# Fourth layer's attention: 64-query chunks of all eight heads, with head mixing and normalisation done by one matrix product

## The diff under test

A chunk becomes 64 queries by 8 heads by 256 keys: four tiles of 16 queries by 8 heads, which fill the 128 partitions. The value side is no longer widened. Instead a 128x128 matrix `wpost` holds the mixing weights between heads of the same query. GpSimd scales its rows by the reciprocals of the row sums (`mix3`, 128x512 a chunk), and the product of the unnormalised exponentials with it does transposition, mixing and normalisation at once: eight products where eight transposes were. ScalarE and VectorE copy the result into `at3`, which holds the mixed weights of a whole image, twice. The value product runs once per image, in two halves in two steps, with 256 queries as columns and 32 output partitions to each product; ScalarE copies the values into `vp3` for it. GpSimd makes the mixed queries in four pieces of 512 columns. The pipeline is up to eleven chunks long and was seven; `staged` runs two groups of eight chunks ahead of its loop where it ran one.

```diff
-        wpost = sb("wpost", [P, H2, C])
+        wpost = sb("wpost", [P, C])
...
-        pT3 = take([P, 2, 8, P])
-        oT3 = take([P, P])
+        mix3 = take([P, 2, 4, P])
+        vp3 = take([P, 2, 2, H2 // 2, 96])
+        oT3 = take([P, HW])
         take = in_arena(wdn.rearrange("p c e h -> p (c e h)"))
-        qx3 = take([P, 2, H2, HW])
-        vx3 = take([P, 2, 2, H2, C])
-
-        l3 = {n: l2[n] for n in L2_END} | {n: sem("l3_" + n) for n in ("qk", "cos", "turned", "sin", "rope", "qx", "vx", "t4")}
+
+        qx3 = take([P, 2, HW // QB, H2, QB])
+
+        at3 = take([P, 2, 2, H2, HW])
...
+        def mixed(kt, pc):
+
+            q = slice(4 * QB * (pc % 4), 4 * QB * (pc % 4) + 4 * QB)
+            return at3[:, pc // 4, kt, :, q].rearrange("p h (t q) -> p t h q", q=QB)
...
+            def l3_qx(b, u, j):
+
+                t = slice(4 * j, 4 * j + 4)
+                x = qk3[:, u, 4 * QB * j:4 * QB * j + 4 * QB].rearrange("p (t q) -> p t q", q=QB)
+                pool.tensor_tensor(qx3[:, u, t, :, :], x.unsqueeze(2).broadcast_to([P, 4, H2, QB]),
+                                   wpre[:, :].unsqueeze(1).unsqueeze(3).broadcast_to([P, 4, H2, QB]), ALU.mult).then_inc(l3["qx"], 1)
+
+            def l3_step(*at):
+                cur, prev = at[:2]
+                row_rs(1, row_tile(at[9]))
                 if prev is not None:
                     m, u = 8 * prev[0] + prev[1], prev[1] % 2
                     pool.wait_ge(l3["rc"], L2_END["rc"] + m + 1)
-                    pool.tensor_tensor(p3[:, u, :, :], p3[:, u, :, :], rc3[:, u, :].unsqueeze(2).broadcast_to([P, 4, HW]),
-                                       ALU.mult).then_inc(l3["norm"], 1)
+                    pool.tensor_tensor(mix3[:, u, :, :], wpost[:, :].unsqueeze(1).broadcast_to([P, 4, P]),
+                                       rc3[:, u, :].unsqueeze(2).broadcast_to([P, 4, P]), ALU.mult).then_inc(l3["norm"], 1)
...
-                    if not isinstance(b, int) or b + 1 < B:
-                        if s % 4 == 0:
-                            l3_h(b + 1, 1 - s // 4)
-                        if s % 4 == 2:
-                            l3_qx(b + 1, 1 - s // 4)
-
+                    more = not isinstance(b, int) or b + 1 < B
+                    if s % 4 < 2:
+                        l3_qx(b, s // 4, s % 4 + 2)
+                    if s % 4 == 0 and more:
+                        l3_h(b + 1, 1 - s // 4)
+                    if s % 4 == 2 and more:
+                        l3_rope(b + 1, 1 - s // 4)
+                    if s % 4 >= 2 and more:
+                        l3_qx(b + 1, 1 - s // 4, s % 4 - 2)
...
+            pool.memset(vp3[:, :, :, :, :], 0.0).then_inc(setup_pool, 1)
...
+            def l3_vs(b, u):
+                act.wait_ge(l3["v"], L2_END["v"] + b + 1)
+                if not isinstance(b, int) or b >= 2:
+                    act.wait_ge(l3["pv"], L2_END["pv"] + b - 1)
+                act.activation(vp3[:, u, :, :, :].rearrange("p t a (h x) -> p (t a h) x", x=48)[:, :, 0:D2],
+                               ps[:, 7, 0:HW].rearrange("p (x d) -> p x d", d=D2), ACT.Copy).then_inc(l3["vs"], 1)
...
                     act.wait_ge(l3["pT"], L2_END["pT"] + 8 * i + 4)
-                    if prev4 is not None:
-                        act.wait_ge(l3["pv"], L2_END["pv"] + i - 1)
-                    act.activation(pT3[:, pc % 2, 0:4, :].rearrange("p t q -> p (t q)"), ps[:, 4, :], ACT.Copy).then_inc(l3["pTs"], 1)
+                    if pc % 4 == 0 and not first(b, 2):
+                        act.wait_ge(l3["pv"], L2_END["pv"] + b - 1)
+                    act.activation(mixed(0, pc), ps[:, 4, :].rearrange("p (t h q) -> p t h q", h=H2, q=QB),
+                                   ACT.Copy).then_inc(l3["pTs"], 1)
...
-            by_chunks(act, 7, l3_step)
+            act.wait_ge(setup_pool, 4)
+            l3_vs(0, 0)
+            by_chunks(act, 11, l3_step)
...
-            def l3_vx(b, u):
-                dve.wait_ge(l3["v"], L2_END["v"] + b + 1)
-                if not isinstance(b, int) or b >= 2:
-                    dve.wait_ge(l3["pv"], L2_END["pv"] + 4 * b - 4)
-                for t in range(2):
-                    ins = dve.tensor_tensor(vx3[:, u, t, :, :], ps[:, 7, t * P:t * P + P].unsqueeze(1).broadcast_to([P, H2, C]),
-                                            wpost[:, :, :], ALU.mult)
-                ins.then_inc(l3["vx"], 1)
...
+                tile8 = row_tile(at[8])
+                if tile8 is not None and tile8[1] == 0:
+                    b = 2 * at[8][0] + at[8][1] // 4
+                    dve.wait_ge(l3["pv"], L2_END["pv"] + b + 1)
+                    dve.wait_ge(l3["proj"], L2_END["proj"] + tile8[0])
+                    dve.tensor_copy(oT3[:, :], ps[:, 6, 0:HW]).then_inc(l3["oTs"], 1)
...
                     dve.wait_ge(l3["pT"], L2_END["pT"] + 8 * i + 8)
-                    if prev4 is not None:
-                        dve.wait_ge(l3["pv"], L2_END["pv"] + i - 1)
-                    dve.tensor_copy(pT3[:, pc % 2, 4:8, :].rearrange("p t q -> p (t q)"), ps[:, 5, :]).then_inc(l3["pTd"], 1)
-                if odd4:
+                    if pc % 4 == 0 and not first(b, 2):
+                        dve.wait_ge(l3["pv"], L2_END["pv"] + b - 1)
+                    dve.tensor_copy(mixed(1, pc), ps[:, 5, :].rearrange("p (t h q) -> p t h q", h=H2, q=QB)).then_inc(l3["pTd"], 1)
...
+            def l3_pv(b, bu, x):
+
+                if x == 0:
+                    pe.wait_ge(l3["vs"], L2_END["vs"] + b + 1)
+                    pe.wait_ge(l3["pTs"], L2_END["pTs"] + 4 * b + 4)
+                    pe.wait_ge(l3["pTd"], L2_END["pTd"] + 4 * b + 4)
+                    if not first(b, 1):
+                        pe.wait_ge(l3["oTs"], L2_END["oTs"] + b)
+                for kt in range(2):
+                    for g in range(4):
+                        ins = pe.matmul(ps[32 * g:32 * g + 32, 6, 0:HW], vp3[:, bu, kt, g, 32 * x:32 * x + 32],
+                                        at3[:, bu, kt, 2 * g + x, :], start=(x == 0 and kt == 0), stop=(x == 1 and kt == 1))
+                if x == 1:
+                    ins.then_inc(l3["pv"], 1)
...
-                    for g in range(4):
-                        ins = pe.matmul(ps[:, 2 * u + g // 2, (g % 2) * HW:(g % 2 + 1) * HW],
-                                        qx3[:, bu, 4 * gp + g, qt * P:qt * P + P], qk3[:, bu, HW:512], start=True, stop=True)
+                    for t in range(4):
+                        ins = pe.matmul(ps[:, 2 * u + t // 2, (t % 2) * HW:(t % 2 + 1) * HW],
+                                        qx3[:, bu, 4 * c4 + t, :, :].rearrange("p h q -> p (h q)"), qk3[:, bu, HW:512],
+                                        start=True, stop=True)
...
+                if prev3 is not None:
+                    pk, pc = prev3
+                    if pc % 4 == 3:
+                        l3_pv(2 * pk + pc // 4, pc // 4, 0)
+                if at[4] is not None:
+                    pk, pc = at[4]
+                    if pc % 4 == 3:
+                        l3_pv(2 * pk + pc // 4, pc // 4, 1)
                 if prev2 is not None:
                     pk, pc = prev2
                     i = 8 * pk + pc
                     pe.wait_ge(l3["norm"], L2_END["norm"] + i + 1)
-                    for h in range(4):
-                        if prev3 is not None and h % 2 == 0:
-                            pe.wait_ge(l3["pTs"] if h == 0 else l3["pTd"], L2_END["pTs"] + i)
-                        for kt in range(2):
-                            pe.transpose(ps[:, 4 + h // 2, ((h % 2) * 2 + kt) * P:((h % 2) * 2 + kt + 1) * P],
-                                         p3[:, pc % 2, h, kt * P:kt * P + P], ident).then_inc(l3["pT"], 1)
-                row_logits(1, tile7, wg)
-                if prev4 is not None and prev4[1] % 2 == 1:
-                    r = 4 * prev4[0] + prev4[1] // 2
-                    pe.wait_ge(l3["oTs"], L2_END["oTs"] + r + 1)
+                    for kt in range(2):
+                        if prev3 is not None:
+                            pe.wait_ge((l3["pTs"], l3["pTd"])[kt], L2_END["pTs"] + i)
+                        for t in range(4):
+                            pe.matmul(ps[:, 4 + kt, t * P:(t + 1) * P], p3[:, pc % 2, t, kt * P:kt * P + P],
+                                      mix3[:, pc % 2, t, :], start=True, stop=True).then_inc(l3["pT"], 1)
...
-                    pe.matmul(ps[:, 7, 0:C], oT3[:, :], mat("o3"), start=True, stop=True).then_inc(l3["proj"], 1)
-                if prev3 is not None:
-                    pk, pc = prev3
-                    i = 8 * pk + pc
-                    bu, gp = pc // 4, pc % 2
-                    pe.wait_ge(l3["vx"], 2 * pk + bu + 1)
-                    if gp == 0:
-                        pe.wait_ge(l3["oTs"], L2_END["oTs"] + 4 * pk + pc // 2)
-                    for h in range(4):
-                        if h % 2 == 0:
```

(147 more changed lines are left out.)

19 lines of the change are left out of this document (4 added, 15 removed).

## The computation

```python
q = x @ Wq.T
k, v = jnp.split(x @ Wkv.T, 2, axis=-1)
q, k, v = (to_heads(q), to_heads(k), to_heads(v))
q = q * cos + rotate_half(q) * sin
k = k * cos + rotate_half(k) * sin
dots = jnp.einsum('bhid,bhjd->bhij', q, k) * scale
dots = jnp.einsum('bhij,gh->bgij', dots, Wpre)
attn = jax.nn.softmax(dots, axis=-1)
attn = jnp.einsum('bhij,gh->bgij', attn, Wpost)
out = jnp.einsum('bhij,bhjd->bhid', attn, v)
out = out.transpose(0, 2, 1, 3).reshape(b, n, H * DH)
return out @ Wo.T + bo
```

## Baseline

| what | value |
|---|---|
| time, median of 3 runs | 1272.15 us (1271.67 to 1277.7) |
| profiled execution, its span | 1276.4 us |
| TensorE busy over the span | 930.3 us (73%) |
| VectorE | 880.1 us (69%) |
| ScalarE | 630.0 us (49%) |
| GpSimd | 632.7 us (50%) |
| GpSimd, normalisation of a chunk (L597, 128x1024), 64 times | 1892 ns each |
| GpSimd, mixed queries of an image (L589, 128x2048) | 3603 ns each |
| VectorE, maximum of a chunk (L1375, 128x1024 out of PSUM), 64 times | 1218 ns each |
| ScalarE, exponential of a head (L879, 128x256), 256 times | 472 ns each |
| ScalarE, copy of half of a chunk out of PSUM (L871, 128x512), 64 times | 598 ns each |

### Profiler output for the unedited kernel

How to read it: one execution, slowest core, us unless ns; L and a number is a source line. 1 busy time by engine, 2 the same in 40 slices (tenths; PEclk the granted TensorE clock), 3 DMA queues, 4 the chain that set the end, 5 groups by cost and what they waited for, 6 DMA issues and landing times. The chain is left out here.

```text
span 1276.4 us, 24261 instructions
## 1 busy us (share of the span) xinstructions
PE 930.3 (73%) x7886; PEld 765.6 (60%) x7886; DVE 880.1 (69%) x1885; ACT 630.0 (49%) x1906; POOL 632.7 (50%) x445
## 2 busy tenths in 40 slices
PE   4777769956999999991036634889989989989107
PEld 2555547845777777771024423788878878878106
DVE  6999955666788778877700007777887787785656
ACT  4999955574676667760012206434444434444111
POOL 4888842234555455550047855655655565563010
PEclk9999979975999999995558866989999899999558
DMA  8500000000000000004013343000000000000202
GB/s 269 149 0 0 1 2 0 0 1 1 2 1 0 0 0 0 0 1 132 4 49 55 54 74 84 1 1 1 0 0 0 0 0 0 0 1 1 66 2 71
DMA packets 44504, 32.67 MB, mean 26 GB/s; under 512 B 3102, under 2 KB 41150, under 8 KB 44454
## 3 DMA queue, kind: packets, MB, share of 16 engines
q1 hardware_dynamic: 38567, 27.59, 7.6%
q0 software_dynamic: 5888, 4.46, 2.5%
HBM read 19.03 MB, written 12.88 MB: 25 GB/s over the span
## 5 line engine op out<-in xcount | busy, mean ns | idle before, releaser
L879 ACT ACTIVATE arena<-ps,arena 128x256 f32<-128x256 f32 x256 | 117.7, 472 | 75.0 <-DVE arena L1375 72.8
L597 POOL TENSOR_TENSOR arena<-arena 128x1024 f32<-128x1024 f32 x64 | 121.1, 1892 | 64.3 <-DVE arena L1365 64.2
L534 POOL TENSOR_TENSOR arena<-arena 128x1024 f32<-128x1024 f32 x64 | 121.1, 1893 | 63.2 <-DVE arena L1169 62.6
L814 ACT ACTIVATE arena<-ps,arena 128x256 f32<-128x256 f32 x256 | 117.7, 472 | 48.3 <-DVE arena L1177 44.8
L1850 PE MATMUL ps<-arena,wdn 128*128 128x128 f32 x1024 | 141.3, 297 | 0.0
L1850 PEld LDWEIGHTS ps<-arena,wdn 128*128 128x128 f32 x1024 | 134.0, 211 | 0.0
L1812 PE MATMUL ps<-arena,wdn 128*128 128x256 f32 x512 | 124.4, 387 | 3.4 <-POOL wdn L589 2.0
L526 POOL TENSOR_TENSOR rrs<-rve,work 128x1 f32<-128x1 f32 x64 | 35.2, 550 | 181.1 <-DVE rve L1132 181.1
L1375 DVE TENSOR_REDUCE arena<-ps 128x4 f32<-128x1024 f32 x64 | 78.0, 1218 | 47.0 <-PE ps L1812 47.0
L1812 PEld LDWEIGHTS ps<-arena,wdn 128*128 128x128 f32 x512 | 96.1, 196 | 15.3 <-POOL wdn L589 2.2
L1177 DVE TENSOR_REDUCE arena<-ps 128x4 f32<-128x1024 f32 x64 | 77.7, 1214 | 7.9 <-PE ps L1669 7.9
(11 more groups left out here) (291 smaller groups left out, 2374.9 us busy)
## 6 DMA issues: line engine op xcount, KB each, us to landing
rows_d<-big SPq DMA_DIRECT2D x2, 2048.0 KB, 8.7
big<-sums_d SPq DMA_DIRECT2D x8, 512.0 KB, 7.2
big<-in_x SPq DMA_DIRECT2D x4, 512.0 KB, 9.5
sums_d<-wdn SPq DMA_DIRECT2D x1, 2048.0 KB, 10.8
sums_d<-tt SPq DMA_DIRECT2D x1, 2048.0 KB, 15.6
out<-wdn SPq DMA_DIRECT2D x8, 256.0 KB, 2.1
arena<-in_wup SPq DMA_DIRECT2D x8, 170.5 KB, 2.5
wdn<-in_wdn SPq DMA_DIRECT2D x1, 1360.0 KB
```

Source lines behind the costliest of these rows:

```text
L534: pool.tensor_tensor(p2[:, u, :, :], p2[:, u, :, :], rc2[:, u, :].unsqueeze(2).broadcast_to([P, 4, HW]), ALU.mult).then_inc(l2["norm"], 1)
L597: pool.tensor_tensor(p3[:, u, :, :], p3[:, u, :, :], rc3[:, u, :].unsqueeze(2).broadcast_to([P, 4, HW]), ALU.mult).then_inc(l3["norm"], 1)
L814: act.activation(p2[:, u, h, :], ps[:, 2 * u + h // 2, (h % 2) * HW:(h % 2 + 1) * HW], ACT.Exp, bias=mx2[:, u, h:h + 1], accum_out=sm2[:, ...
L879: act.activation(p3[:, u, h, :], ps[:, 2 * u + h // 2, (h % 2) * HW:(h % 2 + 1) * HW], ACT.Exp, bias=mx3[:, u, h:h + 1], accum_out=sm3[:, ...
```

## Measured

New time over old: 0.9587, so faster.

| | before | after |
|---|---|---|
| time, median | 1272.34 us (1271.67 to 1277.7, 4 runs) | 1220.3 us (1219.48 to 1224.54, 4 runs) |
| profiled execution, its span | 1276.4 us | 1222.7 us |
| first to last score product of the fourth layer | 376.1 us | 315.3 us |
| from the last score product to the end | 109.8 us | 116.3 us |

The ratio is 0.9587 (95% interval 0.956 to 0.9613): the changed kernel is 52 us faster. The stage lost 60.8 us, and the end of the pipeline gave back 6.5.

A forecast was written before the change was run, and what follows sets the result against it. TensorE was taken to bound the fourth layer's attention, its work unchanged; 1272 us less 37 us of recovered idle time plus 5 us for the longer pipeline gave 1240 us, between 1215 and 1268 us.

The forecast's parts named there:

- What bounds the stage: Fourth layer's attention: TensorE bounds it, with 19 to 21 us of work an image and 2 to 3.5 us idle or lost clock.
- The mixing products: TensorE, each chunk: eight products, sixteen instructions in 2.03 us, replace transposes of 1.04 us, adding 4.0 us an image.
- The value product: TensorE, each image: four times 2.03 us goes, 32 new instructions take at most 4.3 us; 3.8 us removed.
- TensorE's work stays as it was: TensorE, each image: 4.0 us added and 3.8 us removed leave its work near 20.5 us.
- The recovered idle time: VectorE's 2.32 us of widened values goes, GpSimd's long operation is cut in four: 2.3 us an image, 37 us in all.
- The longer pipeline: End of the fourth layer's pipeline: its eleven chunks give back about 5 us.
- The way to slower: Pieces of 32 output partitions do not overlap: 7.6 us value product, 24 us TensorE an image, about 1283 us; slower 0.11.

## Review

### Why the prediction came out as it did

The main cause of the 52 us is a stall of 2.9 us that the old kernel had once an image and the new one has not. In the old kernel one GpSimd operation, the mixed queries of an image (3.60 us), held a VectorE write of 128 columns for 3.76 us in place of 0.34. Behind it stood 2.32 us of widened values. VectorE reads them out of the PSUM bank that TensorE's next projection writes, so TensorE waited 2.86 us, and after the wait TensorE ran for a while at the lower of its two clocks. The number that shows it: with only that GpSimd operation cut in four, and all of TensorE's products left alone, the old kernel took 1219.4 us against 1273.5 us, the time of the whole change. That was shown on the old kernel; the stall was not put back into the new one. The stage from the first to the last score product lasted:

| kernel | stage | TensorE busy | idle | granted clock | time |
|---|---|---|---|---|---|
| before | 376.1 us | 330.6 | 45.5 | 0.94 | 1272.3 us |
| before, GpSimd's operation in four | 322.9 | 314.4 | 8.5 | 0.99 | 1219.4 |
| before, one head of eight widened | 330.8 | 312.5 | 18.4 | 0.99 | 1233.3 |
| before, both | 314.4 | 309.2 | 5.2 | 0.99 | 1212.3 |
| changed | 315.3 | 293.1 | 22.2 | 1.00 | 1220.3 |
| changed, image copy earlier | 312.5 | 296.3 | 16.2 | 0.99 | 1218.1 |
| changed, GpSimd's operation in one | 312.5 | 296.0 | 16.5 | 0.99 | 1215.6 |
| changed, value products in one column group | 389.9 | 367.6 | 22.3 | 1.00 | 1302.2 |

The direction held, and so did the main point that idle time on TensorE is what comes back; how that idle time arose and what the value product costs did not. 1220.3 us lies in the range of 1215 to 1268 us, and the point forecast of 1240 us was 20 us too slow. Step by step:

- **What bounds the stage.** The prediction named TensorE, with 19 to 21 us of work an image and 2 to 3.5 us lost to idle time and clock. The first half was right: the old products took 309.2 us of TensorE where little stalled them, 19.3 us an image of a period of 23.5. The loss was read too small. In the two windows of 80 us that it used, TensorE was busy for 71.44 and 71.45 us at granted clocks of 0.91 and 0.98: 23.5 - 23.5 x 71.44 / 80 x 0.91 = 4.4 us, and 2.9 us by the second. With the stall gone from the old kernel the stage was 61.7 us shorter, 3.9 us an image.
- **The mixing products.** It said sixteen instructions in 2.03 us for a chunk, where the transposes took 1.04. Measured 2.05 us. Right.
- **The value product.** This is the term that was mis-sized. The prediction allowed at most 4.3 us an image, by scaling the third layer's product, whose sixteen instructions of 128 columns into two alternating column groups took 1.07 us. Measured were sixteen of 256 columns into four groups in 1.07 us, 2.14 us an image. With all products sent to one group the sixteen took 3.64 us, so the four groups overlap. Both layers' products come to 1.07 / 16 = 0.067 us an instruction; whether four groups in place of two made up for twice the columns, or each instruction has a least time, no run tells.
- **"TensorE's work stays as it was".** That followed from the term above and failed with it. Against the two runs of the old kernel in which the clock was 0.99 and GpSimd's operation cut, TensorE's busy time fell by 16 to 21 us (309.2 and 314.4 to 293.1). The unit times (4 x 2.03 us gone, 4.0 and 2.14 us added) would give 2.0 us an image or 31 us; the rest was not traced.
- **The recovered idle time.** The prediction counted 2.3 us an image. Idle time fell by 23.3 us, and the clock's share was 16.2 us (busy time from 330.6 to 314.4 with GpSimd's operation in four and the products unchanged): 2.5 us an image. That the size came out is in part luck: the same relief gave the old kernel 3.9 us an image, and new waits in the changed kernel took a part back. It placed the cost ahead of the next maximum, while TensorE's recorded wait was the projection's, for the PSUM bank. And it set the widened values and the long GpSimd operation side by side; the runs show that they made one stall: relieving the second alone gave 53.2 us of stage, the first alone 45.3, both 61.7. It did not name the held write that joins them.
- **The longer pipeline.** Said 5 us, measured 6.5 us.
- **The way to slower.** It assumed that pieces of 32 output partitions do not overlap, at 0.47 us each. They do. Without overlap each took 3.64 / 8 = 0.46 us, and the kernel 1302 us, where it said 1283.

Where did TensorE's smaller work go? The old kernel with both edits and the changed kernel have the same stage, 314.4 and 315.3 us: the changed one has 16.1 us less work and 17.0 us more idle time. Most of that idle time, 16.2 us, is a new wait of the query product for the copy of the next image's inputs, which stood behind a piece of the mixed queries on GpSimd. Moved ahead of that piece, the copy gave only 2.8 us of stage, since the product then waited for VectorE to free the PSUM bank (7.3 us in all) and TensorE's busy time rose by 3.3 us at a granted clock of 0.99. The new pieces on GpSimd bring nothing: with its operation in one again, and so the copy no longer behind a piece, the changed kernel took 1215.6 us, 0.6% less by ratios whose intervals do not overlap. Work put on TensorE costs its full length there (74.6 us more work, 74.6 us more stage), so TensorE sets the pace but for these waits. That the waits ate the saved work is read from the sums of idle time; a kernel without them was not measured.

The Trainium skill, page "SBUF — State Buffer", section "Who interferes with whom", says that VectorE and GpSimd share a pair of ports under an exclusive lock, held for a whole instruction, and that VectorE's `tensor_scalar` can need the pair while its reductions do not. The trace agrees: the held write is a `tensor_scalar` and lasted 3.76 us beside an operation of 3.60, 1.20 us beside pieces of about 1.04, and the maximum took 1.23 us while GpSimd normalised, as at other times. Which of two instructions is held cannot be told from their starts: the held write's record starts 0.08 us ahead of GpSimd's (995.06 and 995.14 us).

The Trainium skill, page "TensorE: Matmul & The Clock Gate", section "Measured speedup vs the span model", has three column tiles at 2.38 times the speed of one after another. Four groups here, in float32 with 256 columns, ran at 3.64 / 1.07 = 3.4 times.

### What to carry to other kernels

An instruction that lasts ten times its usual length on one engine, and ends when another engine's long one does, is a cost of the long one. Look at what stands behind it in that engine's order before you count busy time: cutting one GpSimd operation of 3.60 us in four gave 54 us, as much as a new algorithm for the whole stage. Before a rewrite is credited with its gain, run its smallest part alone on the old kernel. And where TensorE idles for some us at regular intervals, count the slower clock after each stall as well: here 16 us beside 37 us of idle time.

### What was not expected of the hardware

- A held VectorE instruction gets through between two GpSimd operations that follow on each other: with four pieces in a row, 4.04 us together, it was held for 1.20 us.
- The wait that costs the clock is short. With 2.9 us of wait an image the stage ran at a granted clock of 0.94, with 1 us at 0.99.
- Pieces make holds of their own. In the changed kernel the second product of the rotary step, VectorE's multiplication of two operands in SBUF, takes 1208 ns on average, since a piece of GpSimd's runs beside it:

```profile
996.53 1.06 POOL L605 TENSOR_TENSOR wdn<-arena,wpre 128x512 f32<-128x512 f32 x1
997.04 1.10 DVE L1372 TENSOR_TENSOR arena<-arena,const 128x512 f32<-128x512 f32 x1
```

With GpSimd's operation in one, the same product took 758 ns on average.
